# Attention scores from three bfloat16 parts, a lead on raw rows, and a new order of side parts and expert tiles

## The diff under test

Q and K are cut into three bfloat16 parts, and six products of them stand as 48 rows of a bfloat16 matmul; each head has 64 partitions, and a group's four heads are two pairs in two planes. The splits, the store and the loads follow. In the lead, PE transposes raw rows; the mean is taken out of the weights, and the root of the variance is multiplied in after the projection. The first 128 columns of constants and the projection weights have a semaphore of their own, and the reciprocal square root has 9 steps where it had 11. In the attention passes each side part stands behind the slot's second pair. In the last part, the fourth unit's jobs stand one tile earlier, some of its banks differ, and its row marks have a place of their own.

```diff
-SPLITS = 2
-PRODUCTS = 3
-HROWS = 32
+SPLITS = 3
+PRODUCTS = 6
+HROWS = 64
-            QK_st = pb("QK_st", [P, 2, 2, N], F22)
+            QK_st = pb("QK_st", [P, 2, 2, HG // 2, N], BF16)
...
     # scores(): one pair
     for j in range(2):
-        rows = slice(HROWS * (2 * pair + j), HROWS * (2 * pair + j + 1))
-        mm = pe.matmul(S[:, n % 2, j], K_st[rows, i, kt * P:(kt + 1) * P], Q_st[rows, i, qh * HN:(qh + 1) * HN],
+        rows = slice(HROWS * j, HROWS * (j + 1))
+        mm = pe.matmul(S[:, n % 2, j], K_st[rows, i, pair, kt * P:(kt + 1) * P], Q_st[rows, i, pair, qh * HN:(qh + 1) * HN],
                        start=True, stop=True)
...
     # TensorE, a slot of a pass
     values(it, slot - 1)
+    if slot < SLOTS + more - (not more):
+        scores(it, 2 * slot + 3)
     for job, part in side_parts(beside, slot):
         side(job, part)
     if early and slot == EARLY[0]:
         last[0].att_transpose()
     if early and slot == EARLY[1]:
         last[0].project_out()
-    if slot < SLOTS + more - (not more):
-        scores(it, 2 * slot + 3)
...
     # split_of()
-    f.did(v.tensor_scalar(split[:, 0, a].bitcast(I32), ps[:, k].bitcast(I32), HIGH_BITS, None, ALU.bitwise_and))
-    v.tensor_tensor(split[:, 1, a], ps[:, k], split[:, 0, a], ALU.subtract).then_inc(free[k], 1)
+    if self.name == "lead":
+        v.wait_ge(lead_high, 2 * self.hp + a + 1)
+    else:
+        f.did(v.tensor_copy(split[:, 0, a], ps[:, k]))
+    f.wait()
+    v.tensor_tensor(left, ps[:, k], split[:, 0, a], ALU.subtract).then_inc(free[k], 1)
+    self.was_read("qk"[a])
+    f.did(v.tensor_copy(split[:, 1, a], left))
+    f.go(v.tensor_tensor(split[:, 2, a], left, split[:, 1, a], ALU.subtract))
...
     # store_heads(): six stores where there were four
+    for first, end, s in ((0, 3, 0), (3, 5, 1), (5, 6, 2)):
+        eng.dma_start(rows[0, :, first:end], part[:, s, 0].unsqueeze(1).to_broadcast([part.shape[0], end - first, HN])).then_inc(done, 16)
+    for first, end in ((0, 3), (3, 5), (5, 6)):
+        eng.dma_start(rows[1, :, first:end], part[:, 0:end - first, 1]).then_inc(done, 16)
...
     # VectorE, lead
-    layernorm(v, f, [half.front["xn"] for half in (one, two)], X[:, 0:TB], BOTH["st"], BOTH["w"], xn_ready, 2)
-    prepare()
-    one.biases()
-    two.biases()
+    spread(v, f, X[:, 0:TB], BOTH["st"], w, 2)      # mean and variance, as layernorm had them
+    k = one.product("wm")
+    v.tensor_tensor(centred, wqkvg[:], ps[:, k, 0:W0], ALU.subtract).then_inc(free[k], 1)
+    rsqrt(v, f, w[:, 5], w[:, 0], w[:, 1], w[:, 2])
+    v.wait_ge(bias_loaded, 16)
+    for half in (one, two):
+        for u in range(HT):
+            k = half.product(f"m{u}")
+            scale = w[:, 5, half.hp * HT + u:half.hp * HT + u + 1]
+            v.scalar_tensor_tensor(half.front["qk"][:, u], ps[:, k, 0:2 * D], scale, bqkvg[:, 0:2 * D], ALU.mult, ALU.add)
+            v.scalar_tensor_tensor(VG[:, half.hp * HT + u], ps[:, k, 2 * D:W0], scale, bqkvg[:, 2 * D:W0], ALU.mult, ALU.add).then_inc(free[k], 1)
...
     # TensorE, lead
+    pe.wait_ge(mean_weights, 1)
+    k = both[0].bank("wm")
+    pe.matmul(ps[:, k, 0:W0], one_over_d, wqkvg[:], start=True, stop=True).then_inc(full[k], 1)
+    pe.wait_ge(x_first, 16)
     for half in both:
-        half.x_transpose()
+        half.transposed("xT", lambda t: X[:, half.hp * HT + t])
...
     # unit_order(), the tiles of the fourth unit
     put(o, "pos")
     rows(o, 0, 1, 2, 3)
-    put(n, "rms")
-    order.append(("out", 0, None))
+    put(n, "rms", "rms2")
     tile(2)
-    order.append(("home", 2, None))
-    put(n, "rms2")
-    order.extend((("list", 1, None), ("out", 1, None)))
+    order.extend((("home", 2, None), ("out", 1, None)))
+    put(n, "onT.0", "onT.1")
     tile(3)
-    put(n, "onT.0", "onT.1")
+    order.append(("list", 1, None))
+    put(n, "wo1.0", "wo1.1", "ln3")
...
     tile(8)
-    put(n, "top2n")
+    put(n, "pos")
+    rows(n, 0, 1, 2, 3)
     fetch(9)
     tile(9)
-    put(n, "pos")
-    rows(n, 0, 1, 2, 3)
```

More of the change, by code:

```diff
@@ L11 @@
 I32 = mybir.dt.int32
-F22 = mybir.dt.float32r
-HIGH_BITS = -4096
 ALU = mybir.AluOpType
@@ L42 @@
 LOADS = 16 * 2 * HG
-STORES = 16 * 2 * 2
+STORES = 16 * 2 * 3
 H1, DK = 8, 16
@@ L135 @@
 ALL_PLACED = 2
+ONE_DOWN_BANK = 9
 FIRST = tuple(first for first, _ in LISTS[:ALL_PLACED + 1])
@@ L181, in unit_order @@
             put(n + 1, "rest")
-        put(o - 1, "pos")
-        if o >= 1:
-            rows(o - 1, 0, 1, 2, 3)
         put(n, *per_half(0, *FRONT1[1:]))
@@ L188, in unit_order @@
         put(o, "rms", "rms2")
+        put(o - 1, "pos")
+        if o >= 1:
+            rows(o - 1, 0, 1, 2, 3)
         put(n + 1, "hx.0", "hx.1", "h.0", "h.1")
         put(o, "onT.0", "onT.1")
-        put(n + 1, "hadd.0", "hadd.1", "ln2", "ln2a")
+        put(n + 1, "hadd.0", "hadd.1", "ln2")
         if last:
@@ L195, in unit_order @@
         put(n, *per_half(1, *FRONT1[1:]))
+        put(n + 1, "ln2a")
         if n == 0:
@@ L211, in unit_order @@
     tile(1)
-    order.append(("home", 1, None))
+    order.extend((("home", 1, None), ("out", 0, None)))
     put(o, "pos")
     rows(o, 0, 1, 2, 3)
-    put(n, "rms")
-    order.append(("out", 0, None))
+    put(n, "rms", "rms2")
     tile(2)
-    order.append(("home", 2, None))
-    put(n, "rms2")
-    order.extend((("list", 1, None), ("out", 1, None)))
+    order.extend((("home", 2, None), ("out", 1, None)))
+    put(n, "onT.0", "onT.1")
     tile(3)
-    put(n, "onT.0", "onT.1")
+    order.append(("list", 1, None))
+    put(n, "wo1.0", "wo1.1", "ln3")
     fetch(4)
     tile(4)
-    put(n, "wo1.0", "wo1.1", "ln3")
+    put(n, "ln3n")
     fetch(5)
     tile(5)
-    put(n, "ln3n")
+    put(n, "x3T.0", "x3T.1")
+    order.append(("mark", n, None))
     fetch(6)
     tile(6)
-    put(n, "x3T.0", "x3T.1")
+    put(n, "gate")
     fetch(7)
+    put(n, "top2")
     tile(7)
-    put(n, "gate")
+    put(n, "top2n")
     fetch(8)
-    put(n, "top2")
     tile(8)
-    put(n, "top2n")
+    put(n, "pos")
+    rows(n, 0, 1, 2, 3)
     fetch(9)
     tile(9)
-    put(n, "pos")
-    rows(n, 0, 1, 2, 3)
     order.append(("list", 2, None))
@@ L252 @@
 ORDER = unit_order()
-ALONE = ("list", "rows", "home", "out", "ln2", "ln2a", "hx", "hadd", "oT3", "ln3", "ln3n", "rms", "rms2", "top2", "top2n", "recur", "x1n")
+ALONE = ("mark", "list", "rows", "home", "out", "ln2", "ln2a", "hx", "hadd", "oT3", "ln3", "ln3n", "rms", "rms2", "top2", "top2n", "recur", "x1n")
 class Banks:
@@ L274, in at @@
         return bank, (i - first) * per[bank] + n
-RSQRT_STEPS = 11
+RSQRT_STEPS = 9
 LN_STEPS = 4 + 3 + 3 + 1 + RSQRT_STEPS
@@ L284, in rsqrt, with spread @@
     s.did(v.tensor_scalar(out.bitcast(I32), half.bitcast(I32), -1.0, RSQRT_MAGIC, ALU.mult, ALU.add))
[L285 to L291, removed]
+    s.did(v.tensor_tensor(t, out, out, ALU.mult))
+    s.did(v.scalar_tensor_tensor(t, t, -1.0, x, ALU.mult, ALU.mult))
+    s.did(v.tensor_scalar(half, t, 1.0, ROOT_SERIES[0], ALU.add, ALU.mult))
+    for constant in ROOT_SERIES[1:4]:
+        s.did(v.scalar_tensor_tensor(t, half if constant == ROOT_SERIES[1] else t, constant, half, ALU.add, ALU.mult))
+    s.did(v.scalar_tensor_tensor(out, t, 1.0, out, ALU.add, ALU.mult))
+def spread(v, s, x, st, w, halves=1):
     v.memset(w[:, 6], 0.0)
@@ L306, in layernorm @@
     s.did(v.tensor_tensor(w[:, 0], w[:, 3], w[:, 4], ALU.add))
+def layernorm(v, s, out, x, st, w, ready):
+    spread(v, s, x, st, w)
     rsqrt(v, s, w[:, 5], w[:, 0], w[:, 1], w[:, 2])
[L308 to L312, removed]
+    for t in range(HT):
+        ins = v.tensor_scalar(out[:, t], x[:, t], w[:, 6, t:t + 1], w[:, 5, t:t + 1], ALU.subtract, ALU.mult)
+    ins.then_inc(ready, 1)
 def build(nc, x, w_qkvg, b_qkvg, qn_w, kn_w, w_o0, b_o0, w_gates, u_gates, b_gates, w_h, u_h, b_h, c_in,
@@ L376, in build @@
                   ("shrink", B - 1, B, 0, 1, 1)]
-        banks.phase("lead", 0, 1, [("xT0", 6), ("xT1", 7)] + [(f"m{u}{hp}", u) for hp in range(2) for u in range(HT)] +
+        banks.phase("lead", 0, 1, [("xT0", 6), ("xT1", 7), ("wm0", 4)] + [(f"m{u}{hp}", u) for hp in range(2) for u in range(HT)] +
                     [("q0", 4), ("k0", 5), ("q1", 6), ("k1", 7)])
@@ L396, in build @@
         for job, u, a in ORDER:
+            if u == len(UNITS) - 1 and job == "x2T" and a == 0:
+                pair = itertools.cycle(((6, 7), (2, 3)))
             if job == "tile":
                 if u == 0:
-                    turns = itertools.cycle((0, 1, 4))
+                    turns = itertools.cycle((4, 5, 0, 1))
                 flush = u == FIRST[-1]
                 turned = [u] * (u in FIRST) + [u + 1] * (u + 1 < NTL and u + 1 not in FIRST)
-                down = [(f"dn.{u - 1}", 5 if u <= 2 else 4 + (u - 1) % 2)] * (u > 0)
+                down = [(f"dn.{u - 1}", 5 if u <= ONE_DOWN_BANK else 4 + (u - 1) % 2)] * (u > 0)
                 late += down * flush
```

(102 more changed lines are left out.)

28 lines of the change are left out of this document (13 added, 15 removed).

## What the kernel has to compute

```
# block 1: 16 heads of 8, 1024 rows, for each of 4 batches
xn = layernorm(x)
qg = xn @ Wq + bq                     # 128 columns of Q and 16 gates
Q, gate = qg[..., :128], qg[..., 128:]
K, V = xn @ Wk + bk, xn @ Wv + bv
Q, K = rmsnorm(Q, qn_w), rmsnorm(K, kn_w)   # per head
attn = softmax(Q @ K.T / sqrt(8))
x = x + (attn @ V * sigmoid(gate)) @ Wo + bo
# block 2: recurrence over batch, gates sigmoid, sigmoid, tanh
# block 3: linear attention, 8 heads of 16, chunked, causal
# block 4: top 2 of 8 experts, 128 -> 512 (gelu) -> 128
```

## The kernel as it stood

| what | value |
|---|---|
| median of 3 runs | 1040.54 us (1040.16 to 1041.07) |
| profiled execution, its own time | 1042.47 us |
| its span in the trace | 1040.7 us |
| PE busy | 919.9 us (88%) |
| ACT busy | 680.1 us (65%) |
| DVE busy | 488.9 us (47%) |
| exponentials of the scores, ACT | 512, 495.7 us |
| value matmuls, PE | 2048, mean 609 ns |
| score matmuls, PE | 1024, mean 500 ns |
| 300 to 560 us: PE, ACT, DVE busy; granted clock | 251.01, 223.30, 104.87 us; 1.00 |
| 850 to 950 us: PE, ACT, DVE busy; DMA share | 87.26, 46.04, 52.78 us; 0.56 |

### One profiled run, no edit

How to read it: one execution, slowest core, us unless ns; L and a number is a source line. 1 busy time by engine, 2 the same in 40 slices (tenths; PEclk the granted TensorE clock), 3 DMA queues, 4 the chain that set the end, 5 groups by cost and what they waited for, 6 DMA issues and landing times.

```text
span 1040.7 us, 19811 instructions
## 1 busy us (share of the span) xinstructions
PE 919.9 (88%) x6623; PEld 488.8 (47%) x6623; DVE 488.9 (47%) x1657; ACT 680.1 (65%) x957; POOL 160.3 (15%) x183
## 2 busy tenths in 40 slices
PE   3289999999999999999999999799999987999990
PEld 1123232333333333333332334477878777888880
DVE  6805326264363453453411315576777746742334
ACT  1078989888888888888888985435253443545560
POOL 3000000000000000000000020000060606677541
PEclk9589999999999999999999999899898989999996
DMA  5330331402302302302911500000010244568877
GB/s 164 77 106 2 117 99 64 151 2 93 124 0 91 124 0 91 124 0 101 299 34 50 165 1 1 1 1 2 2 40 5 70 142 124 180 198 275 281 259 242
DMA packets 65021, 101.46 MB, mean 97 GB/s; under 512 B 8094, under 2 KB 43814, under 8 KB 64938
## 3 DMA queue, kind: packets, MB, share of 16 engines
q1 hardware_dynamic: 59378, 90.50, 27.4%
q0 software_dynamic: 4320, 8.53, 2.3%
q10 hardware_dynamic: 1248, 1.45, 0.6%
HBM read 57.72 MB, written 47.86 MB: 101 GB/s over the span
## 4 chain that ended last, share of the span: by engine, by line
PE 61%; DVE 12%; ACT 10%; issue 8%; DMA 4%; SPq 2%; ACTq 1%; DVEq 0%; POOL 0%; POOLq 0%
PE ps L1627 18%; PE ps L1613 14%; ACT prob L1384 6%; PE ps L1758 3%; PE ps L1743 3%; PE ps L1580 2%; PE ps L1727 2%; PE ps L1577 2%; PE ps L1851 2%; PE ps L1816 2%; PE ps L1504 2%; PE ps L1526 2%; DMA rr<-xrows 1%; DVE st L1135 1%; PE ps L1722 1%
## 5 line engine op out<-in xcount | busy, mean ns | idle before, releaser
L1384 ACT ACTIVATE prob<-ps 128x1024 f32<-128x1024 f32 x512 | 495.7, 1023 | 109.2 <-PE ps L1613 102.0
L1627 PE MATMUL ps<-prob,V_st 128*32 128x512 f32 x2048 | 274.7, 609 | 0.0
L1613 PE MATMUL ps<-QK_st 32*128 32x512 f32 x1024 | 205.5, 500 | 27.3 <-ACT prob L1384 13.8
L1613 PEld LDWEIGHTS ps<-QK_st 32*128 32x128 f32 x1024 | 79.5, 183 | 174.7 <-ACT prob L1384 136.7
L783 POOL COPY V_st<-VG 128x256 f32<-128x256 f32 (+1 forms) x16 | 7.1, 444 | 551.2 <-PE ps L1627 537.2
L843 POOL DMA_INDIRECT yrows<-prob,home_int x71 | 70.1, 987 | 44.7 <-DVE home_int L1211 24.6
L835 POOL DMA_INDIRECT xrows<-xrow,idx x64 | 63.6, 993 | 78.3 <-DVE idx L1312 59.8
L1627 PEld LDWEIGHTS ps<-prob,V_st 128*32 128x32 f32 x2048 | 40.4, 108 | 63.2 <-issue 63.0
L1071 DVE RECIPROCAL rden<-ps 128x16 f32<-128x16 f32 x32 | 8.2, 255 | 124.1 <-PE ps L1669 124.1
L1401 ACT ACTIVATE V_st<-ps 128x256 f32<-128x256 f32 (+1 forms) x46 | 15.4, 335 | 55.0 <-PE ps L1734 55.0
L925 DVE TENSOR_TENSOR front<-ps,bqkvg 128x256 f32<-128x256 f32 x28 | 11.9, 423 | 74.5 <-PE ps L1526 72.9
(11 more groups left out here) (327 smaller groups left out, 1297.5 us busy)
## 6 DMA issues: line engine op xcount, KB each, us to landing
xrows<-pad SPq DMA_DIRECT2D x8, 2376.0 KB, 9.5
QK_st<-packed_weights SPq DMA_DIRECT2D x24, 578.0 KB, 4.5
QK_st<-qk_rows SPq DMA_DIRECT2D x124, 96.0 KB
front<-packed_weights SPq DMA_DIRECT2D x15, 578.0 KB, 5.0
qk_rows<-split SPq DMA_DIRECT2D x12, 512.0 KB, 3.3
packed_weights<-in_w SPq DMA_DIRECT2D x2, 2048.0 KB
prob<-yrows SPq DMA_DIRECT2D x8, 512.0 KB, 7.3
tg<-packed_weights SPq DMA_DIRECT2D x7, 578.0 KB, 4.1
```

The source lines that it names most:

```text
L1384: act.activation(prob[:, n % PROBS], S[:, n % 2], ACT.Exp).then_inc(probs_ready, 1)
L1613: mm = pe.matmul(S[:, n % 2, j], K_st[rows, i, kt * P:(kt + 1) * P], Q_st[rows, i, qh * HN:(qh + 1) * HN], start=True, stop=True)
L1627: mm = pe.matmul(O[VW * j:VW * (j + 1), qh], V_st[:, i, kt, j], prob[:, (2 * slot + j // 2) % PROBS, j % 2], start=(kt == 0), stop=(kt == ...
```

## A guess before measuring

The prediction took PE to set the pace before and ACT to bound the attention passes after: 1040.5 - 56 (passes) - 3 (lead) - 5 (behind attention) = 976 us, 8 in 10 between 948 and 1010 us.

## Measured

New time over old: 0.973, so faster.

The kernel became faster, by less than half of what was forecast: 1014.56 us median of 4 runs (1006.79 to 1016.15), against 1040.8 us before. The ratio is 0.973, with a 95% interval of 0.9681 to 0.978. A second set of runs gave 1012.07 us against 1042.77 us, ratio 0.9717 (0.9688 to 0.9745).

The account below looks back on a forecast made before the run.

Parts of the forecast that it names:

- the size of the bfloat16 pair: Attention passes, PE: a score pair is bounded by its columns, so bfloat16 halves it to 0.22 us, two pairs 0.43 us.
- the term of 56 us for the passes: Attention passes: 0.22 us less in each of 256 slots, 56 us less in all.
- the forecast's 2.08 us a slot: Attention passes: ACT becomes the bound at 2.08 us a slot, including leftovers from longer side parts and side work on ACT.
- The forecast's route to a slower kernel, near 1065 us: Attention passes: 64-row products don't halve or overlap the other pair; PE's slot 2.40 us, about 0.1 more; slower given 0.06.
- the side part behind the second pair fills PE's wait: Attention passes: ACT gets both pairs before PE turns aside; the side part fills the wait for the next free buffer.
- The base: Attention passes before the change: 256 slots from about 54 us to 643 us, 589 us or 2.30 us a slot.
- adding up two slots: Attention passes before the change, PE: pair B 0.43, values 0.99, side 0.54, four score products 0.44; two slots about 4.5 us.
- The lead: Before attention: raw rows start projections about 5 us earlier, longer splits and two stores return about 2; 3 us less.
- earlier routing and shorter roots: Behind attention: earlier routing shortens one wait like the 5.38 us for gathered rows; with shorter roots, 5 us less.

## Review

### Why the prediction was wrong

The forecast was 976 us, with 948 to 1010 us as its range; the kernel took 1014.56 us, 4.6 us above the range. The direction was right.

The main cause of the measured gain is that a bfloat16 score pair with another tile shape behind it occupies PE for 0.32 us where a float32r pair took 0.43 us, in passes where PE, and not ACT, sets the pace. The attention passes shrank from 582.2 to 556.6 us, 25.6 us less in the profiled executions, where 26 us lie between the medians. With the short pairs but the old order of side parts the passes took 565.0 us, 17 us less than before; the new order then brought 8 us more. The new order alone, with float32r pairs, cost 15.7 us.

The passes of four profiled executions show what each part did: the kernel before, the short pairs in the old order, the changed kernel, and the new order with float32r pairs (window and its length, then busy time and count of PE, PEld, DVE, ACT and POOL, then granted clock, DMA share, GB/s):

```profile
54.60:636.81 582.21, 560.50 (x3605) 188.87 (x3606) 222.99 (x716) 503.84 (x536) 13.00 (x24) 0.99 0.25 81
```
```profile
52.35:617.35 565.00, 532.44 (x3607) 155.11 (x3606) 228.16 (x702) 501.46 (x536) 12.78 (x24) 0.99 0.26 83
```
```profile
52.64:609.21 556.57, 539.13 (x3606) 157.90 (x3604) 228.50 (x702) 509.31 (x536) 14.22 (x24) 0.99 0.27 84
```
```profile
56.25:654.02 597.77, 589.13 (x3604) 203.46 (x3604) 223.59 (x716) 520.54 (x536) 12.68 (x24) 0.99 0.24 78
```

The short pairs in the old order took 28 us off PE's busy time and left it 11 us more idle. The new order then cut the idle time by 15 us and added 7 us of busy time. With float32r pairs it cut the idle time by 13 us too, but added 29 us of busy time. The granted clock was 0.99 in all four, so it is no rival here.

The step that failed is the size of the bfloat16 pair. The forecast halved 0.43 us to 0.22 us, took 1.96 us for PE's slot, level with ACT's, and concluded that ACT would bound the passes. Measured, a pair takes 0.32 us whenever something of another tile shape stands behind it, and the new order puts values or a side part behind most pairs. With nothing between two pairs, the second started 0.23 us after the first, so the pair's own stream is 0.23 us, close to the forecast, and about 0.1 us is paid at the change of shape (64 x 128 for scores, 128 x 32 for values, 128 x 128 for side parts). The forecast put that term at nothing. A change of type is not the reason: with bfloat16 values behind it the pair still took 0.32 us. The Trainium skill, TensorEngine Tiling (Array Packing), section Key Properties, states that changing the tiling mode drains TensorE; the trace agrees, at about 0.1 us a change here. The 0.43 us that was halved came from a pair with such a change behind it; how much of it was stream no run shows, as two float32r pairs side by side started within 0.01 us of each other.

With 0.32 us the slot sums to 0.32 + 0.53 + 0.32 + 1.00 = 2.17 us, above ACT's 1.96 us. So the term of 56 us for the passes measured 25.6 us: the forecast's 2.08 us a slot come to 533 us, and the passes took 24 us more. That PE and not ACT is the bound was shown by taking work from PE: with the value products in bfloat16 the passes fell to 504.4 us, and only there was ACT busy in 70.36 of 72 us.

The forecast's route to a slower kernel, near 1065 us, was that two pairs could no longer overlap. Its mechanism is real: with float32r pairs the new order alone, which takes that overlap away, was 15.7 us slower. The shorter pair outweighed it.

That the side part behind the second pair fills PE's wait was right, but with the short pairs it was worth 7 to 8 us: putting the old order back cost 7.0 us, and the trace of that run shows PE idle for 1.08 us between two adjacent pairs behind a tanh on ACT. An estimate made after the result, from the steps alone, that the old order would be up to 12 us faster was wrong as well; it left out what PE waits behind ACT's side work.

The base was slightly off: the passes ran 582 us and not 589 us, which had counted work behind the last exponential. In adding up two slots the forecast also left out the first score pair and its wait, 0.56 us in the trace before (202.55 to 203.11 us): the terms that it names make 3.93 us of the 4.5, with values and side part counted twice.

The lead was forecast 3 us shorter and was 2.0 us shorter in the profiled executions; the projections started 3.3 us earlier, not 5, because PE's first product waited for the projection weights until 8.88 us.

Behind the passes 5 us were forecast for earlier routing and shorter roots together. The roots were mis-sized: with 11 steps put back the kernel ended about 10 us later. The earlier routing had the wrong sign: with the last part's old order, banks and place of the row marks put back together, the kernel took 1005.01 us against 1012.07 us, so the new order costs 7 us by the medians. Why it does is open; the profiled executions of both spend 396 us there, and only the granted clock (0.957 to 0.965 with the old order, 0.949 to 0.957 with the new) goes with the difference. Single executions say little here: the changed kernel's last part took 395.8 to 403.0 us in the four profiled executions that had it unaltered.

### What to carry to other kernels

Split the time of a short matmul group into its stream and the cost of what follows it before scaling it with a type: here 0.32 us was 0.23 us of stream and about 0.1 us for a change of tile shape. Count the changes of shape in a slot when work is reordered; an order that feeds the next engine sooner gained 8 us in the passes with short pairs and lost 16 us there with pairs that had overlapped. Sum each engine's slot before and after, and test the claimed bound by making one engine's share shorter.

### What the runs showed that was not expected

Two steps less in a reciprocal square root gained about 10 us, nearly all of it behind the passes. A last part ordered to close PE's gaps was 7 us slower than the order it replaced, in executions with a lower granted clock (0.949 to 0.957 against 0.957 to 0.965).

With the value products in bfloat16 PE was busy in 61.13 of 72 us of a window in the passes, and the granted clock was 1.00 in that window, but 0.92 over its passes and 0.914 over the execution, against 0.99 and 0.958 in the changed kernel. The time still fell, to 961.54 us in one run, 51 us below the changed kernel's 1012.07 us.
